# Graph attention layer on one core: the attention weights in a PSUM bank, the projection in one PSUM bank

## The chip, the cores and the metric

The kernel runs on one core of a Trainium2 chip. The metric is the device time of one execution in microseconds (us); less is better. A core has TensorE (PE, matrix products), VectorE (DVE), ScalarE (ACT), GpSimd (POOL) and SyncE (SP). They work in parallel, each through its own queue of instructions, in order, and meet only at semaphores. SBUF is the working memory. PSUM is a small second memory of eight banks into which PE writes, and which DVE and ACT can read and write too.

## The reference

One layer of a graph transformer over 2048 nodes with 256 features and 8 heads. A node attends to its neighbours by the adjacency matrix, and to itself.

```python
mask = adj.astype(jnp.float32) + jnp.eye(n, dtype=jnp.float32)
q = (h @ Wq.T + bq).reshape(n, N_HEADS, D_K)      # k and v alike
scores = jnp.einsum('nhd,mhd->hnm', q, k) / jnp.sqrt(jnp.float32(D_K))
scores = jnp.where(mask[None, :, :] == 0, jnp.float32(-1000000000.0), scores)
attn = jax.nn.softmax(scores, axis=-1)
ctx = jnp.einsum('hnm,mhd->nhd', attn, v).reshape(n, D_MODEL)
attn_out = ctx @ Wo.T + bo
h1 = _layer_norm(h + attn_out, ln1_g, ln1_b)
ff = jax.nn.relu(h1 @ W1.T + b1) @ W2.T + b2
h2 = _layer_norm(h1 + ff, ln2_g, ln2_b)
```

The adjacency has about four ones in a row of 2048, so the kernel treats it as sparse.

## The kernel before

The nodes are cut into 16 tiles of 128 (one node per partition). At first PE makes keys, values and queries of all tiles; keys and values go to a table in HBM (`kv_table`). DVE scans each row of the adjacency for the first eight column numbers of neighbours (`scan`, L1008). POOL then fetches, tile by tile, seven rows of the table for every node with indirect DMAs, one for each neighbour slot (`gather`, `rows_of`, L446); slot eight is the node's own row and is loaded by SP. The tiles' rows live in a ring of three buffers, `gath`: tile t may be fetched only when tile t-3 has been used up (`open_gather` waits for `weighed`).

The nodes with eight or more neighbours are collected on the way into a seventeenth item, the "long" one, which has up to sixteen slots. It comes at place 15, between tiles 14 and 15. Its preparation stands in POOL's queue among the gathers: `long_own` after tile 12 (the adjacency row and x of each long node), `long_first` in two halves after tiles 13 and 14, `long_rest` (eight more) ahead of tile 15. DVE scans those rows once more (`scan_long`, L1186) after item 11.

DVE's work for an item p, in the order of its queue: `products` (L1068, gathered keys times query, 128x2048), `scores` (L1075, their sums), mask, maximum, shift, then a scan of a later tile in the items 0 to 7, three tiny steps of the layer norms (`roots`, L1139 to L1145) that wait for ACT's `guess` of the item before, `sums`, `inverse`, `weights` (L1110: exponentials times the inverse of their sum, 128x64, into `wts`), `weigh` (L1119: gathered values times `wts`, 128x2048, into `pv`), and `ln2_out` (L1154).

PE's work in its round p: `residual_1(p)` (x, transposed, starts the sum in the projection's bank), `sum_slots(p)` (L594, sums `pv` over the slots), a quarter of the feed-forward layer of item p-1 (L612), `project(p)` (L602), the other three quarters, `second_layer(p-1)` (L625, waits for ACT's `hid`), and `turn_norm(p)` (L633), which waits for `normed`: that ACT has normalized item p out of the projection's bank. ACT's queue has `exponent(p+1)` ahead of `relu(p-1)` (L824), so the `hid` that PE waits for stands behind DVE's scores of two items later.

The projection's bank is 0 or 2 in turn (`wo_bank`). Banks 0 to 3 hold the queries' products at first (`q_done` counts their copies).

Of the kernel before, what the change touches and what calls it, by code (L numbers as in the profile page):

```python
# [11 lines left out]
ACT = mybir.ActivationFunctionType  # L12
AX = mybir.AxisListType

P = 128
N = 2048
D = 256
H = 8
DK = D // H
FF = 1024  # L20
T = N // P
# [6 lines left out]
WIDE = 2 * SLOTS  # L28
# [20 lines left out]
def tile_of(p):  # L49

    return p if p < LONG else None if p == LONG else p - 1
# [6 lines left out]
def build(nc, x, x_t, adj, w_kvq, bias_row, w_o, w_1, b_1, w_2, ln_rows, ln1_columns, out):  # L58
    kv_table = nc.dram_tensor("kv_table", (N, 2 * D), F32).ap()
    with ExitStack() as ctx:  # L60
        def sb(name, shape, dt=F32):
            return ctx.enter_context(nc.sbuf_tensor(name, shape, dt))

        def sem(name):
            return ctx.enter_context(nc.semaphore(name))
# [40 lines left out]
        pv = sb("pv", [P, 2, SLOTS, D])  # L106
        sc = sb("sc", [P, WIDE, H])
        ex = sb("ex", [P, WIDE, H])
        wts = sb("wts", [P, WIDE, H])
        mx = sb("mx", [P, H])  # L110
        lsum = sb("lsum", [P, H])
        rinv = sb("rinv", [P, H])
# [3 lines left out]
        xn = sb("xn", [P, D])  # L116
# [11 lines left out]
        rstd = sb("rstd", [P, 2, 2])  # L128
# [5 lines left out]
        shift1 = sb("shift1", [P, 2])  # L134
# [50 lines left out]

        psum = ctx.enter_context(nc.psum_tensor("psum", [P, 8, 512], F32))
        bank = [psum[:, b] for b in range(8)]
        KV_BANK, CTX_BANK, TURN_BANK, FF1_BANK, FF2_BANK = 4, 1, 3, 4, 6


        kv_weights_in = sem("kv_weights_in")
# [24 lines left out]
        q_done = sem("q_done")  # L216
# [38 lines left out]
        normed = sem("normed")  # L255
# [269 lines left out]
        def _(pe):  # L525
# [5 lines left out]
            def add_turned(dst, src):  # L531
                for k in range(KD):
                    mm(dst[:, bass.ts(k, P)], src[:, k], eye[:], is_transpose=True, start=k == 0, stop=False, skip_group_check=True)

            def add_row_sum(dst, src, alone):
                for k in range(KD):
                    last = mm(dst, src[:, k], ones[:, 0:1], start=alone and k == 0, stop=alone and k == KD - 1, skip_group_check=True)  # L537
                return last
# [26 lines left out]
                last.then_inc(q_product, 1)  # L565

            def wo_bank(p):
                return bank[2 * (p % 2)][:, 0:D + 1]

            def fold_b2():  # L570
                for f in range(FB):
# [2 lines left out]
                last.then_inc(b2_folded, 1)  # L574

            def residual_1(p):
                if p >= 2:
                    pe.wait_ge(normed, p - 1)
                t = tile_of(p)
                if t is None:  # L580
                    pe.wait_ge(long_x_biased, 1)
                add_turned(wo_bank(p), xt[:, t] if t is not None else long_xt)
                if t is None:
                    add_row_sum(wo_bank(p)[:, D:D + 1], long_xt, False)
# [14 lines left out]
            def project(p):  # L599
                pe.wait_ge(ctx_copied, p + 1)  # L600
                for k in range(KD):
                    last = mm(wo_bank(p), ctx_t[:, k], wo[:, k], start=False, stop=k == KD - 1, skip_group_check=True)  # L602
                last.then_inc(wo_done, 1)
# [67 lines left out]
            for p in range(ITEMS + 1):  # L671
                if p < ITEMS:
                    residual_1(p)
                    sum_slots(p)
# [100 lines left out]
        def _(act):  # L775
            af = nc.scalar.activation
# [59 lines left out]
            def row_squares(p, n, bank_of_rows, done):  # L836
                u = (p + 1) % 2
                af(spare_squares[:, n], bank_of_rows[:, 0:D], ACT.Square, bias=minus_mean[:, u, n:n + 1],  # L838
                   accum_out=sumsq[:, u, n:n + 1]).then_inc(done, 1)

            def spread_1(p):
                rows = bank[2 * (p % 2)]
                mean = minus_mean[:, (p + 1) % 2, 0:1]
                t = tile_of(p)
                act.wait_ge(wo_done, p + 1)
                if t is not None:
                    af(mean, rows[:, D:D + 1], ACT.Identity, bias=x_mean[:, t:t + 1], scale=-1.0 / D).then_inc(mean1_ready, 1)
                else:
                    af(mean, rows[:, D:D + 1], ACT.Copy, scale=-1.0 / D).then_inc(mean1_ready, 1)
                act.wait_ge(mean1_ready, p + 1)  # L850
                if p >= 1:
                    act.wait_ge(sumsq1_ready, p)
                row_squares(p, 0, rows, sumsq1_ready)
# [24 lines left out]
            def normalize(p):  # L878
                u = (p + 1) % 2
                act.wait_ge(rstd_ready, p + 1)  # L880
                af(shift1[:, u:u + 1], minus_mean[:, u, 0:1], ACT.Copy, scale=rstd[:, u, 0:1]).then_inc(shift1_ready, 1)
                act.wait_ge(shift1_ready, p + 1)
                if p >= 1:
                    act.wait_ge(h1_turned, p)
                af(xn[:], bank[2 * (p % 2)][:, 0:D], ACT.Identity, bias=shift1[:, u:u + 1], scale=rstd[:, u, 0:1]).then_inc(normed, 1)

            def h1_copy(p):
                act.wait_ge(h1_turned, p + 1)
# [34 lines left out]
            for j in range(ITEMS + 2):  # L923
# [8 lines left out]
                if 0 <= j - 1 < ITEMS:  # L932
                    spread_1(j - 1)
# [19 lines left out]
                if 0 <= j - 1 < ITEMS:  # L953
                    normalize(j - 1)
# [25 lines left out]
        def _(dve):  # L980
# [70 lines left out]
            def width(p):  # L1051
                return SLOTS if tile_of(p) is not None else WIDE
# [53 lines left out]

            def weights(p):
                dve.wait_ge(inverse_ready, p + 1)
                n = width(p)
                v.tensor_tensor(wts[:, 0:n], ex[:, 0:n], rinv[:].unsqueeze(1).to_broadcast([P, n, H]), ALU.mult).then_inc(weights_ready, 1)  # L1110

# [104 lines left out]
            for j in range(ITEMS + 3):  # L1216
# [18 lines left out]
                if now:  # L1235
                    sums(j)
                    inverse(j)
                    weights(j)
                    weigh(j)
# [125 lines left out]
```

## Time and profile before

| | us |
|---|---|
| median of 3 runs | 311.59 (310.09 to 312.73) |
| profiled execution, its own time | 309.32 |
| span of the profiled execution, first to last instruction | 307.1 |
| PE busy | 253.6 (83%) |
| DVE busy | 232.4 (76%) |
| POOL busy | 197.6 (64%) |
| ACT busy | 156.1 (51%) |

All times of rows count from the start of the span. A busy share is a mean over stages that have different limits; so the views by stage and in order of time say more than this table.

### The profile page before, as it was taken

Reading aid. Unit: us, or ns where it says so; the run is one execution under the profiler, and the core shown is the slowest. Engines: PE = TensorE matmul, PEld = TensorE weight load, DVE = VectorE, ACT = ScalarE, POOL = GpSimd, SP = SyncE. Lnnn points to the kernel's source line nnn. Section 1 sums busy time; section 2 is a strip of 40 time slices with the busy share of each in tenths; the row PEclk is TensorE's granted clock in tenths of the full one; section 3 lists DMA queues with packets and bytes.
Section 4 is the critical chain, followed back from the end, with each engine's and each line's share of the span. In section 5 each row is a group of like instructions: output and inputs, shape, how many; then the busy total and the mean of one; then the engine's idle time right before and its main releaser. Section 6 shows DMA issues by size and latency. Waiting matters only on the chain.

```text
span 307.1 us, 4770 instructions
## 1 busy us (share of the span) xinstructions
PE 253.6 (83%) x1548; PEld 217.0 (71%) x1548; DVE 232.4 (76%) x345; ACT 156.1 (51%) x470; POOL 197.6 (64%) x154
## 2 busy tenths in 40 slices
PE   2999999939479998978989998990999770999880
PEld 1444578929378897877979897990899660899770
DVE  0696961599899999999999999959966929963111
ACT  1054345035477785776846546641564632355651
POOL 6570047887888888788888888888887878100011
PEclk9999999557599999999999999997799996699995
DMA  7999969998879774444535324361544214100000
GB/s 235 350 401 402 356 206 347 374 386 307 279 234 270 239 237 105 126 109 100 157 111 146 98 95 132 92 249 46 158 141 116 74 32 121 28 2 20 17 17 16
DMA packets 31528, 53.23 MB, mean 173 GB/s; under 512 B 6953, under 2 KB 12717, under 8 KB 31387
## 3 DMA queue, kind: packets, MB, share of 16 engines
q1 hardware_dynamic: 18248, 28.20, 27.7%
q0 software_dynamic: 10528, 19.98, 21.9%
q10 hardware_dynamic: 2726, 4.73, 4.1%
q8 instruction: 13, 0.21, 0.3%
q14 instruction: 13, 0.11, 0.1%
HBM read 61.49 MB, written 6.42 MB: 221 GB/s over the span
## 4 chain that ended last, share of the span: by engine, by line
PE 33%; DVE 31%; POOL 15%; issue 13%; DMA 3%; ACT 2%; POOLq 1%; DVEq 0%; ACTq 0%
PE psum L549 10%; DVE sc L1075 7%; DVE prod L1068 7%; POOL gath L446 7%; POOL adj_ring L446 7%; PE psum L625 6%; DVE idx L1008 5%; PE psum L564 5%; PE psum L537 4%; PE psum L612 4%; PE psum L594 3%; DVE pv L1119 2%; DMA xt<-in_x_t_dram 2%; DVE outs L1154 1%; PE psum L602 1%
## 5 line engine op out<-in xcount | busy, mean ns | idle before, releaser
L446 POOL DMA_INDIRECT gath<-kv_table,idx x112 | 154.4, 1379 | 54.7 <-issue 54.7
L625 PE MATMUL psum<-w,hid 128*128 128x256 f32 x272 | 67.5, 405 | 22.1 <-ACT hid L824 22.1
L625 PEld LDWEIGHTS psum<-w,hid 128*128 128x128 f32 x272 | 53.8, 203 | 31.5 <-ACT hid L824 23.6
L612 PE MATMUL psum<-h_t,w 128*128 128x128 f32 x544 | 67.3, 276 | 0.9 <-ACT h_t L892 0.9
L612 PEld LDWEIGHTS psum<-h_t,w 128*128 128x128 f32 x544 | 65.0, 192 | 2.1 <-ACT h_t L892 1.1
L594 PE MATMUL psum<-eye,pv 128*128 128x128 f32 x288 | 37.6, 289 | 12.8 <-DVE pv L1119 12.8
L594 PEld LDWEIGHTS psum<-eye,pv 128*128 128x128 f32 x288 | 34.7, 151 | 14.7 <-issue 9.1
L793 ACT ACTIVATE squares<-adj_ring,minus_half 128x2048 f16<-128x2048 int32 x16 | 32.0, 1997 | 23.0 <-DVE stage L1001 17.7
L1068 DVE TENSOR_TENSOR prod<-gath,q 128x2048 f32<-128x2048 f32 x16 | 36.6, 2290 | 6.9 <-DMA gath<-kv_table,idx 6.9
L1075 DVE TENSOR_REDUCE sc<-prod 128x64 f32<-128x2048 f32 x18 | 41.1, 2286 | 0.6
L1119 DVE TENSOR_TENSOR pv<-gath,wts 128x2048 f32<-128x2048 f32 x16 | 36.7, 2292 | 1.9 <-DVE wts L1110 0.5
L824 ACT ACTIVATE hid<-psum,b_fold 128x128 f32<-128x128 f32 x136 | 37.2, 374 | 1.5 <-PE psum L612 1.4
L1008 DVE FIND_INDEX8 idx<-needles,adj_ring 128x8 uint32<-128x2056 int32 x16 | 36.6, 2293 | 0.0
L549 PE MATMUL psum<-wkvq,xt 128*128 128x512 f32 x64 | 30.0, 632 | 5.9 <-DMA xt<-in_x_t_dram 5.9
L892 ACT ACTIVATE h_t<-psum,h_shift,ln_cols 128x128 f32<-128x128 f32 x34 | 13.7, 453 | 29.8 <-PE psum L633 29.8
L549 PEld LDWEIGHTS psum<-wkvq,xt 128*128 128x128 f32 x64 | 12.8, 203 | 22.3 <-issue 15.5
L486 POOL DMA_INDIRECT out_dram<-long_out,long_ids x1 | 1.0, 1006 | 32.8 <-issue 32.8
L1128 DVE SCALAR_TENSOR_TENSOR half<-psum,minus_mean,ln 128x256 f32<-128x256 f32 x17 | 8.1, 479 | 15.5 <-ACT spare_squares L838 15.3
L602 PE MATMUL psum<-wo,ctx_t 128*128 128x257 f32 x68 | 18.6, 398 | 0.0
L817 ACT ACTIVATE ctx_t<-psum 128x256 f32<-128x256 f32 x17 | 6.5, 384 | 20.4 <-PE psum L594 20.4
L830 ACT ACTIVATE ex<-sc 128x64 f32<-128x64 f32 (+1 forms) x17 | 4.3, 253 | 24.5 <-DVE sc L1097 24.5
L838 ACT ACTIVATE spare_squares<-psum,minus_mean 128x256 bf16<-128x256 f32 x34 | 16.1, 473 | 1.1
(135 smaller groups left out, 302.2 us busy)
## 6 DMA issues: line engine op xcount, KB each, us to landing
adj_ring<-in_adj_dram SPq DMA_DIRECT2D x64, 256.0 KB, 8.5
kv_table<-stage ACTq DMA_DIRECT2D x16, 256.0 KB, 5.6
gath<-kv_table SPq DMA_DIRECT2D x16, 256.0 KB, 3.3
w<-in_w_dram SPq DMA_DIRECT2D x2, 1024.0 KB, 10.4
out_dram<-outs SPq DMA_DIRECT2D x15, 128.0 KB, 3.0
gath<-kv_table,idx POOLq DMA_INDIRECT x112, 3.9
xt<-in_x_t_dram SPq DMA_DIRECT2D x3, 512.0 KB, 9.5
wkvq<-in_w_kvq_dram SPq DMA_DIRECT2D x1, 512.0 KB, 4.7
```

Of the source, the lines that this page charges most:

```text
L446: pool.indirect_dma_start(dst, None, table, bass.IndirectOffsetOnAxis(ap=ids, axis=0), bounds_check=N - 1, oob_is_err=False).then_inc(done ...
L549: last = mm(b, xt[:, t, k], wkvq[:, k, 0:2 * D], start=k == 0, stop=k == KD - 1)
L594: last = mm(bank[CTX_BANK][:, bass.ts(k, P)], pv[:, a, s, bass.ts(k, P)], eye[:], is_transpose=True, start=k == 0 and a == parts[0] and s ...
L602: last = mm(wo_bank(p), ctx_t[:, k], wo[:, k], start=False, stop=k == KD - 1, skip_group_check=True)
L612: last = mm(bank[FF1_BANK + f // HALF_FB][:, bass.ts(f % HALF_FB, P)], w1[:, k, bass.ts(f, P)], h1_t[:, k], start=f % HALF_FB == 0 and k = ...
L625: last = mm(dst, hid[:, f], w2[:, f], start=False, stop=f == FB - 1, skip_group_check=True)
L793: af(squares[:], adj_ring[:, r, 0:N], ACT.Square, bias=minus_half[:, 0:1], accum_out=plain[:, t:t + 1]).then_inc(checked, 1)
L824: last = af(hid[:, f], bank[FF1_BANK + f // HALF_FB][:, bass.ts(f % HALF_FB, P)], ACT.Relu, bias=b1_fold[:, f:f + 1])
L1008: v.max_index(idx[:, t], needles[:], adj_ring[:, r]).then_inc(scanned, 1)
L1068: v.tensor_tensor(prod[:], keys(p, a)[:, :, 0:D], rows.unsqueeze(1).to_broadcast([P, SLOTS, D]), ALU.mult).then_inc(prods_ready, 1)
L1075: v.tensor_reduce(sc[:, a * SLOTS:(a + 1) * SLOTS].rearrange("p s h -> p (s h)"), prod[:].rearrange("p s (h d) -> p (s h) d", d=DK), AX.X, ...
L1119: last = v.tensor_tensor(pv[:, home].rearrange("p s (h d) -> p s h d", d=DK), keys(p, a)[:, :, D:2 * D].rearrange("p s (h d) -> p s h d", ...
```

## The change

The tile `wts` goes from SBUF to PSUM bank 2 (128 columns of it), so `weights` writes PSUM and `weigh` has one input in SBUF (the gathered values) and one in PSUM. The projection, which used banks 0 and 2 in turn, uses bank 0 alone; therefore `residual_1(p)` waits for `normed` of item p-1 in place of p-2. The first `weights` also waits for all copies of queries (bank 2 was one of theirs).

```diff
-        wts = sb("wts", [P, WIDE, H])
...
-        KV_BANK, CTX_BANK, TURN_BANK, FF1_BANK, FF2_BANK = 4, 1, 3, 4, 6
+        KV_BANK, WO_BANK, CTX_BANK, WTS_BANK, TURN_BANK, FF1_BANK, FF2_BANK = 4, 0, 1, 2, 3, 4, 6
+        wts = bank[WTS_BANK][:, 0:WIDE * H].rearrange("p (s h) -> p s h", h=H)
...
             def wo_bank(p):
-                return bank[2 * (p % 2)][:, 0:D + 1]
+                return bank[WO_BANK][:, 0:D + 1]
...
             def residual_1(p):
-                if p >= 2:
-                    pe.wait_ge(normed, p - 1)
+                if p >= 1:
+                    pe.wait_ge(normed, p)
...
             def spread_1(p):
-                rows = bank[2 * (p % 2)]
+                rows = bank[WO_BANK]
...
-                af(xn[:], bank[2 * (p % 2)][:, 0:D], ACT.Identity, bias=shift1[:, u:u + 1], scale=rstd[:, u, 0:1]).then_inc(normed, 1)
+                af(xn[:], bank[WO_BANK][:, 0:D], ACT.Identity, bias=shift1[:, u:u + 1], scale=rstd[:, u, 0:1]).then_inc(normed, 1)
...
             def weights(p):
                 dve.wait_ge(inverse_ready, p + 1)
+                if p == 0:
+                    dve.wait_ge(q_done, T)
```

No instruction changes its place. On PE one more wait appears. The rows are PE's queue at the turn from round 0 to round 1: `xn` is the normalized item, `xt` the input that starts the next projection.

```order
 L633 MATMUL psum<-eye,xn 128x128 [waits normed]
 L633 MATMUL psum<-eye,xn 128x128
-L533 MATMUL psum<-eye,xt 128x128 x2
+L533 MATMUL psum<-eye,xt 128x128 [waits normed]
+L533 MATMUL psum<-eye,xt 128x128
 L594 MATMUL psum<-eye,pv 128x128 [waits weighed,ctx_copied]
 L594 MATMUL psum<-eye,pv 128x128 x15
```

The new wait at L533 stands right behind L633, whose own wait is for the same count of the same semaphore.

## Rows read from the trace of the kernel before

**Rows 1.** The chain that ended last, share of the span by engine (page).
```profile
PE 33%; DVE 31%; POOL 15%; issue 13%; DMA 3%; ACT 2%; POOLq 1%; DVEq 0%; ACTq 0%
```

**Rows 2.** Stages: length, busy (x count) of PE, PEld, DVE, ACT, POOL; clock; DMA.
```profile
105.43:163.12 57.69, 51.09 (x363) 47.00 (x363) 55.44 (x79) 40.03 (x125) 47.63 (x34) 1.00 0.50 138
...
199.59:253.69 54.10, 42.50 (x293) 39.03 (x292) 38.32 (x58) 24.74 (x89) 44.34 (x33) 0.94 0.40 117
...
260.31:267.00 6.69, 6.69 (x18) 5.38 (x19) 6.48 (x10) 2.22 (x8) 1.48 (x2) 0.55 0.11 27
```

**Rows 3.** Timeline, DVE, items 3 and 4: start, length, instruction [idle before].
```profile
105.43 2.29 DVE L1119 TENSOR_TENSOR pv<-gath,wts 128x2048 f32<-128x2048 f32 x1
...
108.03 2.28 DVE L1068 TENSOR_TENSOR prod<-gath,q 128x2048 f32<-128x2048 f32 x1
110.35 2.29 DVE L1075 TENSOR_REDUCE sc<-prod 128x64 f32<-128x2048 f32 x1
```

**Rows 4.** Timeline, POOL, the same stretch: three gathers in a row.
```profile
106.07 2.52 POOL L446 DMA_INDIRECT gath<-kv_table,idx  x1 [0.30 <-issue]
108.90 2.29 POOL L446 DMA_INDIRECT gath<-kv_table,idx  x1 [0.31 <-issue]
111.49 1.00 POOL L446 DMA_INDIRECT gath<-kv_table,idx  x1 [0.30 <-issue]
```

**Rows 5.** Timeline, POOL, 163 to 252: gathers begun under a pv; the last of the long item.
```profile
163.44 2.83 POOL L446 DMA_INDIRECT gath<-kv_table,idx  x1 [0.30 <-issue]
...
175.04 2.84 POOL L446 DMA_INDIRECT gath<-kv_table,idx  x1 [0.30 <-issue]
...
187.10 2.85 POOL L446 DMA_INDIRECT gath<-kv_table,idx  x1 [0.30 <-issue]
...
198.05 2.01 POOL L446 DMA_INDIRECT long_x<-in_x_dram,long_ids  x1 [0.30 <-issue]
...
215.79 2.84 POOL L446 DMA_INDIRECT adj_ring<-kv_table,long_ids  x1 [0.30 <-issue]
...
228.06 2.22 POOL L446 DMA_INDIRECT gath<-kv_table,idx  x1 [0.30 <-issue]
...
240.61 2.83 POOL L446 DMA_INDIRECT adj_ring<-kv_table,rest_ids  x1 [0.31 <-issue]
...
250.25 1.00 POOL L446 DMA_INDIRECT adj_ring<-kv_table,long_ids  x1 [0.30 <-issue]
```

**Rows 6.** Timeline, DVE, 199 to 266: instructions that waited for gathers, and two of the long item.
```profile
202.57 2.35 DVE L1186 SCALAR_TENSOR_TENSOR adj_ring<-col_no,long_code,adj_ring 128x2048 int32<-128x2048 f16 x1 [2.98 <-DMA adj_ring<-in_adj_dram,long_ids]
...
233.15 2.36 DVE L1068 TENSOR_TENSOR prod<-gath,q 128x2048 f32<-128x2048 f32 x1 [3.35 <-DMA gath<-kv_table,idx]
...
242.89 2.28 DVE L1068 TENSOR_TENSOR prod<-adj_ring,long_q 128x2048 f32<-128x2048 f32 x1
...
253.69 2.29 DVE L1068 TENSOR_TENSOR prod<-adj_ring,long_q 128x2048 f32<-128x2048 f32 x1 [6.20 <-DMA adj_ring<-kv_table,long_ids]
...
261.17 4.49 DVE L1119 TENSOR_TENSOR pv<-adj_ring,wts 128x2048 f32<-128x2048 f32 x2
```

**Rows 7.** Timeline, PE, 214 to 271: groups of matmuls [idle before them].
```profile
214.70 5.61 PE L625 MATMUL psum<-w,hid 128*128 128x256 f32 x16 [7.43 <-ACT hid L824]
...
240.36 3.72 PE L625 MATMUL psum<-w,hid 128*128 128x256 f32 x16 [1.71 <-ACT hid L824]
...
244.35 1.91 PE L594 MATMUL psum<-eye,pv 128*128 128x128 f32 x16
...
260.31 6.69 PE L625 MATMUL psum<-w,hid 128*128 128x256 f32 x16 [9.07 <-ACT hid L824]
...
267.63 3.69 PE L594 MATMUL psum<-eye,pv 128*128 128x128 f32 x32
```

**Rows 8.** Groups by line: DVE with a PSUM input, and its twin with SBUF alone.
```profile
L1128 DVE SCALAR_TENSOR_TENSOR half<-psum,minus_mean,ln 128x256 f32<-128x256 f32 x17 | 8.1, 479 | 15.5 <-ACT spare_squares L838 15.3 <-issue 0.2
L1154 DVE SCALAR_TENSOR_TENSOR outs<-half,rstd,ln 128x256 f32<-128x256 f32 x16 | 7.7, 479 | 0.2
```

## The prediction

> **What bounds the kernel now.** I read the chain of work that ended last first: PE and DVE share most of it, and POOL has 15% and "issue" 13% [rows 1]. In the chain in order of time, nearly all of POOL's part and most of "issue" (the pause between two gathers) lie in one stretch, the last third before the tail. So the question differs by stage, and I went on with the table of stages and the timelines.
>
> From 105 to 163 us DVE is busy 55.44 of 57.69 us: DVE sets the pace [rows 2]. From 199.59 to 253.69 it is busy only 38.32 of 54.10 [rows 2], and three of its idle pieces end when gathered rows land: 2.98 us ahead of the scan of the long rows, 3.35 ahead of the products of tile 14, 6.20 ahead of the long item's second half, 12.53 together [rows 6]. POOL never rests there: gather follows gather after 0.30 us [rows 5]. In this stage POOL is the bound, and the three idle pieces are what a faster POOL can win.
>
> Now why POOL is slow. A gather takes 1.00 us, one every 1.30 [rows 4]. Some take 2 to 3 us. The gather at 106.07 began under the pv multiplication of 105.43 (ends 107.72) and ended at 108.59, 0.87 after it. The next, at 108.90, began under the products of 108.03 (end 110.31) and ended at 111.19, again 0.88 later [rows 3, 4]. The third, at 111.49, lies wholly under the reduction of 110.35, which reads one tensor, and took 1.00. So a multiplication that reads two SBUF tensors holds up a gather that starts under it until 0.87 us after its end; a one-tensor instruction doesn't.
>
> **The change part by part.** *Weights in PSUM.* The pv multiplication then reads one tensor from SBUF and one from PSUM. I take it to be like the one-tensor reduction: no gather held. The trace has no gather that starts under an instruction with this mix, so the other bound is that nothing changes; that is the first rival. The products (L1068) still read two SBUF tensors and still hold gathers.
>
> The Trainium skill bears on this in SBUF — State Buffer, section "Who interferes with whom". It says that a DVE instruction with two SBUF inputs contends with a GpSimd instruction that reads SBUF, and one with a single SBUF input does not; by that the hold goes. But the same section also infers that a tensor_tensor leaves the making of DMA descriptors alone, because it takes only the shared read interface; by that pv would hold no gather now and the sum would be 0. Here the trace differs: 2.52 and 2.29 in place of 1.00 [rows 4].
>
> Where is it worth something? Not before 156 us. There POOL is at the limit of its ring: the gathers of tile t need the values of tile t-3, so POOL, made faster, would only stand at `open_gather` until that pv is done, and then meet the products that follow 0.31 us later (107.72 to 108.03 [rows 3]). Its first gather after these ends at the same time as now. DVE sets the pace there and never waits for a gather, so the gain is 0.
>
> From 163 us on items have no scan, DVE is quicker, and POOL falls behind its ring; from there every us counts until the last gather of the long item, 250.25 to 251.25 [rows 5]. Seven gathers in this stretch began under a pv: 2.83, 2.84, 2.85, 2.01, 2.84, 2.22, 2.83, together 18.42; at 1.00 each they would take 7.00. That is 11.42 us less [rows 5]. Some comes back, because gathers that pass a pv meet the next products at another phase. Counted the other way: between the start of a pv and the end of the products behind it (4.88 us [rows 3]) two gathers get through now and three then, so one more per item, 7 x 1.30 = 9.1. I walked POOL's queue from 163.44 with the rule above (1.30 per gather; end of a two-SBUF multiplication plus 0.87), moving DVE along. Checkpoints: the adjacency rows of the long nodes are issued 5.2 us earlier, so DVE's 2.98 is gone; tile 14 is complete 9.4 earlier, so the 3.35 is gone too; the last long gather ends at 240.4 in place of 251.25: 10.8 us. I take 10.8, bounds 9.1 and 11.4.
>
> DVE starts the long item's second half 2.44 us after that gather's end (253.69 less 251.25 [rows 5, 6]), so at 242.8 in place of 253.69. Is DVE there by itself? Its first half stood at 242.89 after the first two waits; without these 6.3, but with about 0.6 more of waiting for ACT's `guess` (PE's rounds move up less than DVE), it starts at 237.2, and with 4.6 us for it and its reduction DVE is ready at 241.8. So POOL is still last, by 1 us: 10.9 us gained at this point.
>
> *PE behind it.* PE sat idle 9.07 us for `hid`, which hangs on this item's scores through ACT's queue, and then its 16 matmuls took 6.69 us at a granted clock of 0.55 [rows 2, 7]; the same 16 took 3.72 after an idle piece of 1.71 [rows 7]. That is the lower of the two levels, 1.2 GHz, after an idle stretch. The sum over slots then began at 267.63, though the long item's pv had ended at 265.66 [rows 6, 7]: 2.0 us late. In the changed kernel PE's earlier rounds move up about 4.7 us (the sum of item 14, 244.35 now [rows 7], comes at 239.6, held by PE's own work), while `hid` moves up 10.9. So the idle piece shrinks from 9.07 to about 2.9. Idle 7.43 and 9.07 were both followed by slow matmuls, idle 1.71 was not [rows 7]. 2.9 is nearer to 1.71, so I take full speed, 2.4 GHz. Then the sum waits for pv alone and starts at 254.9: 12.7 us earlier. With slow matmuls it stays 10.9 (10.2 if the earlier slow group at 214.70 speeds up and leaves a longer idle piece). Behind it the tail is PE's and ACT's own chain and moves along unchanged.
>
> *Edits costed at nothing.* One projection bank: the new wait of `residual_1` stands in PE's queue right behind L633, which waits for the same `normed`; it is met when PE gets there. That cover is the order in PE's queue; were `residual_1` put ahead of L633, ACT's whole layer norm would show in each round. The wait for all query copies at item 0 is met: ACT's later work for that item comes after them in its queue. PSUM operands: the two DVE twins, one reading PSUM and one SBUF alone, both average 479 ns [rows 8], so pv stays at 2.29. DVE writing PSUM has no row; the small `weights` is 128x64, and I take no change. Above, 0.1 us on each of 12 items on DVE's pace would be 1.2.
>
> The skill's VectorE: DVE Perf Modes, section "The TRN2 errata — SBUF-src ops pay a fixed extra latency per instruction", gives DVE 62 cycles more with a PSUM source, an estimate of 0.065 us, 0.8 over 12 items; rows 8 show no such difference.
>
> **Sum.** Against the profiled execution, 309.32 us (span 307.1 and 2.2 around it): 10.9 at the long item's second half (10.8 by POOL's walk, rounded at the landing), 1.8 more by PE's late sum, 12.7 in all, 296.6. That execution lies 2.27 below the median of the runs shown (311.59), so the median to expect is 298.9. Own bounds: gains of 9.1 to 14 (with DVE itself last, and both slow groups of PE gone), 297.6 to 302.5.
>
> **The rivals.**
> 1. *The hold stays*, since the instruction has two tensor inputs wherever they lie. For: no row shows the mix. Against: all that is seen held lies under two SBUF inputs. The time is then unchanged, 311.6.
> 2. *PE becomes the bound.* PE is busy 42.50 of 54.10 us in the POOL stage [rows 2], so it has little to give. If it fell to the lower clock in the rounds that now follow closer, 3.0 us for each L625 group (6.69 less 3.72 [rows 7]) over two rounds would cost 6 and the clock gain would be lost: 12.7 less 1.8 less 6 leaves 5, 306.6. Against: idle pieces get shorter.
> 3. *Slower: pv is slow with a PSUM operand*, read 32 times over per element. Twelve pv up to 199 us lie on DVE's pace, so the gain is eaten at 12.7 / 12 = 1.1 us each; at half rate (2.29 more) it is 27.5 less 12.7, slower by 15, 326. For: no row shows a repeated read from PSUM. Against: the twins' 479 ns.
>
> **Chances.** Forecast 0.74, PE bound 0.08, hold stays 0.12, slower 0.06. A difference of about 1% (3.1 us) is what a measurement of this kernel can tell from no change. Faster 0.82, same 0.12, slower 0.06. Range: the forecast's bounds with the runs' spread (1.5 below), reaching up to most of rival 2: 296 to 306.
>
> **What would show it.** Gathers under the pv multiplication at 1.00 us, and those under the products still up to about 3; the mean of L446's gathers near 1.23 in place of 1.379; DVE's waits of 2.98 and 3.35 gone and the 6.20 down to about 1; the idle piece of PE ahead of L625 near 260 short, with the clock full after it; the stage 105 to 163 as long as now. It would be wrong if the gathers still took 2.8 us under pv, if pv or `weights` got longer, or if POOL's gain turned into PE idle or slow time.

## Result and profile after

The changed kernel took 297.4 us in the median of 4 runs (295.95 to 299.79), against 311.17 (310.09 to 312.73) for the kernel before: ratio 0.9574, 95% interval 0.9517 to 0.9631. The forecast was 298.9. The ratios here and below compare only runs in the faster of two states, while a median is over all runs, so a ratio is not the quotient of two medians. The profiled execution took 295.95 us with a span of 294.2; before it was 309.32 and 307.1, so its span is 12.9 shorter.

The chain of work that ended last, share of the span by engine (page), answers to [rows 1]. POOL's share fell from 15% to 10%, PE's grew from 33% to 37%.

```profile
PE 37%; DVE 32%; issue 12%; POOL 10%; DMA 3%; ACT 3%; POOLq 0%; DVEq 0%; ACTq 0%
```

The stages of the changed kernel (columns as in [rows 2]). The first stretch is cut at the same two times as in [rows 2], and DVE is as busy in it; from the pv that opens it to the one that ends it (105.55 to 162.91) it is 57.36 us, before 57.69. The second starts at the same time as in [rows 2] and is cut at 242.00, 0.12 ahead of the point where it ends there, DVE's start on the long item's second half (242.12): 42.53 us to that point in place of 54.10, while DVE's work in it is nearly the same (37.78 for 38.32). The third is the last L625 group of matmuls ahead of the long item's sum; its clock is 0.68.

```profile
105.43:163.12 57.69, 51.43 (x365) 47.31 (x364) 55.68 (x80) 40.37 (x126) 41.49 (x34) 1.00 0.50 139
...
199.59:242.00 42.41, 38.05 (x263) 35.29 (x262) 37.78 (x57) 23.41 (x84) 34.17 (x28) 0.96 0.42 112
...
248.73:254.14 5.41, 5.41 (x18) 4.44 (x19) 5.24 (x6) 2.22 (x8) 1.49 (x2) 0.68 0.12 29
```

Timeline of POOL (start, length, instruction [idle before]), against [rows 4, 5]. Gathers that start under a pv multiplication take 1.00 us (106.19, 163.22, 197.71). A gather that starts under the products of 108.15 still takes 2.62. Ahead of that one POOL waits 1.50 us for pv: it stands at its ring limit. The last long gather ends at 239.73, not 251.25.

```profile
106.19 0.99 POOL L446 DMA_INDIRECT gath<-kv_table,idx  x1 [0.30 <-issue]
108.68 2.62 POOL L446 DMA_INDIRECT gath<-kv_table,idx  x1 [1.50 <-DVE pv L1121]
...
163.22 1.00 POOL L446 DMA_INDIRECT gath<-kv_table,idx  x1 [0.30 <-issue]
...
197.71 1.00 POOL L446 DMA_INDIRECT gath<-kv_table,idx  x1 [0.30 <-issue]
...
237.33 2.40 POOL L446 DMA_INDIRECT adj_ring<-kv_table,long_ids  x1 [0.31 <-issue]
```

Timeline of DVE, against [rows 3, 6]. The scan of 199.16 and the products of 226.06 start without an idle piece (before 2.98 and 3.35); the second half of the long item waits 0.94 in place of 6.20.

```profile
105.55 2.29 DVE L1121 TENSOR_TENSOR pv<-gath,psum 128x2048 f32<-128x2048 f32 x1
108.15 2.28 DVE L1068 TENSOR_TENSOR prod<-gath,q 128x2048 f32<-128x2048 f32 x1
...
196.56 2.29 DVE L1121 TENSOR_TENSOR pv<-gath,psum 128x2048 f32<-128x2048 f32 x1
199.16 2.34 DVE L1188 SCALAR_TENSOR_TENSOR adj_ring<-col_no,long_code,adj_ring 128x2048 int32<-128x2048 f16 x1
...
226.06 2.29 DVE L1068 TENSOR_TENSOR prod<-gath,q 128x2048 f32<-128x2048 f32 x1
...
238.89 2.29 DVE L1075 TENSOR_REDUCE sc<-prod 128x64 f32<-128x2048 f32 x1
242.12 2.29 DVE L1068 TENSOR_TENSOR prod<-adj_ring,long_q 128x2048 f32<-128x2048 f32 x1 [0.94 <-DMA adj_ring<-kv_table,long_ids]
...
249.60 4.48 DVE L1121 TENSOR_TENSOR pv<-adj_ring,psum 128x2048 f32<-128x2048 f32 x2
```

Timeline of PE, against [rows 7]. The long item's sum (L594, 32 matmuls) starts at 254.78, before at 267.63: 12.85 earlier. What follows is as long as it was: 294.2 less 254.78 is 39.42, 307.1 less 267.63 is 39.47.

```profile
211.28 5.41 PE L625 MATMUL psum<-w,hid 128*128 128x256 f32 x16 [4.36 <-ACT hid L824]
...
248.73 5.41 PE L625 MATMUL psum<-w,hid 128*128 128x256 f32 x16 [3.10 <-ACT hid L824]
...
254.78 3.69 PE L594 MATMUL psum<-eye,pv 128*128 128x128 f32 x32
```

Groups by line (busy, mean ns of one, idle before): the mean gather is 1210 ns; pv and the small `weights`, now with PSUM, take 2288 and 232 ns.

```profile
L446 POOL DMA_INDIRECT gath<-kv_table,idx x112 | 135.6, 1210 | 64.1 <-issue 52.7
...
L1121 DVE TENSOR_TENSOR pv<-gath,psum 128x2048 f32<-128x2048 f32 x16 | 36.6, 2288 | 1.5
...
L1112 DVE TENSOR_TENSOR psum<-ex,rinv 128x64 f32<-128x64 f32 x16 | 3.7, 232 | 0.6
```

### The profile page after: what moved, and what is told of

Read it like the earlier page. It is cut to its first block, busy times and chain, and to the rows that moved or that the text cites. A ratio compares the mean times of both kernels' runs of the same rounds, so it can differ in the third digit from the quotient of the medians.

```text
span 294.2 us, 4771 instructions
## 1 busy us (share of the span) xinstructions
PE 251.9 (86%) x1548; PEld 215.8 (73%) x1548; DVE 232.2 (79%) x345; ACT 156.1 (53%) x470; POOL 176.7 (60%) x154
## 4 chain that ended last, share of the span: by engine, by line
PE 37%; DVE 32%; issue 12%; POOL 10%; DMA 3%; ACT 3%; POOLq 0%; DVEq 0%; ACTq 0%
PE psum L549 10%; DVE sc L1075 8%; DVE prod L1068 8%; PE psum L625 7%; POOL adj_ring L446 6%; DVE idx L1008 6%; PE psum L564 5%; PE psum L612 4%; PE psum L537 4%; PE psum L594 4%; POOL gath L446 4%; DVE pv L1121 3%; DMA xt<-in_x_t_dram 2%; DMA adj_ring<-kv_table,long_ids 2%; PE psum L602 2%
## 5 line engine op out<-in xcount | busy, mean ns | idle before, releaser
L446 POOL DMA_INDIRECT gath<-kv_table,idx x112 | 135.6, 1210 | 64.1 <-issue 52.7
L625 PE MATMUL psum<-w,hid 128*128 128x256 f32 x272 | 65.9, 398 | 11.3 <-ACT hid L824 11.3
L625 PEld LDWEIGHTS psum<-w,hid 128*128 128x128 f32 x272 | 52.6, 198 | 20.1 <-ACT hid L824 12.5
L594 PE MATMUL psum<-eye,pv 128*128 128x128 f32 x288 | 37.6, 289 | 12.5 <-DVE pv L1121 12.5
L594 PEld LDWEIGHTS psum<-eye,pv 128*128 128x128 f32 x288 | 34.7, 151 | 14.3 <-issue 8.7
L1121 DVE TENSOR_TENSOR pv<-gath,psum 128x2048 f32<-128x2048 f32 x16 | 36.6, 2288 | 1.5
L564 PE MATMUL psum<-wkvq,xt 128*128 128x256 f32 x64 | 15.7, 378 | 0.0
```

What stands on the lines that cost most here:

```text
L446: pool.indirect_dma_start(dst, None, table, bass.IndirectOffsetOnAxis(ap=ids, axis=0), bounds_check=N - 1, oob_is_err=False).then_inc(done ...
L564: last = mm(b, xt[:, t, k], wkvq[:, k, 2 * D:3 * D], start=False, stop=k == KD - 1, skip_group_check=True)
L594: last = mm(bank[CTX_BANK][:, bass.ts(k, P)], pv[:, a, s, bass.ts(k, P)], eye[:], is_transpose=True, start=k == 0 and a == parts[0] and s ...
L625: last = mm(dst, hid[:, f], w2[:, f], start=False, stop=f == FB - 1, skip_group_check=True)
L1121: last = v.tensor_tensor(pv[:, home].rearrange("p s (h d) -> p s h d", d=DK), keys(p, a)[:, :, D:2 * D].rearrange("p s (h d) -> p s h d", ...
```

## The experiments

The start of the kernel differs between executions: the last pv ahead of the long scan begins between 196.5 and 200.4 us in the traces below (204.6 in e4, which has more work for DVE ahead of it). So beside the ratio to the kernel before I compare a distance inside one trace, from the start of that pv to the start of the long item's sum on PE. It is called **the late stage** here: 70.73 us before (267.63 less 196.90), 58.22 after (254.78 less 196.56). Diffs are against the changed kernel where nothing else is said.

| kernel | ratio to before, interval | late stage, us |
|---|---|---|
| changed kernel | 0.9574 [0.9517, 0.9631] | 58.22 |
| e1 weights in SBUF, one projection bank | 0.9987 [0.9941, 1.0034] | 68.86 |
| e2 PSUM weights early only | 0.9978 [0.9928, 1.0027] | 71.75 |
| e3 PSUM weights late only | 0.9567 [0.9482, 0.9652] | 58.88 |
| e4 query row in PSUM too (two runs) | 0.9741 [0.9677, 0.9805] | 58.32 |
| e5 PE kept busy, misplaced | 0.9936 [0.9885, 0.9986] | 65.15 |
| e6 before, PE kept busy, misplaced | 1.0539 [1.0463, 1.0615] | 76.13 |
| e7 PE kept busy | 0.9617 [0.9555, 0.9679] | 60.30 |
| e8 before, PE kept busy | 1.0004 [0.9956, 1.0052] | 70.20 |
| e9 query row in PSUM, items 13 to 15 | 0.9568 [0.9495, 0.9640] | 58.57 |
| e10 e7 and e9 together | 0.9522 [0.9464, 0.9581] | 55.67 |
| e11 changed kernel again | 0.9609 [0.9543, 0.9675] | 59.29 |
| e12 e10 again | 0.9500 [0.9434, 0.9566] | 55.66 |

The late stage differs between executions too. The changed kernel has 58.22 in its first profile and 59.29 in e11's, and e3, whose code is the same there, 58.88. PE's group of 16 matmuls behind an idle piece of 4.36 or 4.37 us took 5.41, 6.52 and 6.04 in these three. So a difference of about 1 us between two profiles shows nothing by itself.

**e1_proj_only: one part of the change alone.** The single projection bank stays, the weights go back to SBUF.

```diff
+        wts = sb("wts", [P, WIDE, H])
...
-        wts = bank[WTS_BANK][:, 0:WIDE * H].rearrange("p (s h) -> p s h", h=H)
```

> Only the projection moves to one PSUM bank; the attention weights stay in SBUF. The hold theory (a multiplication that reads two SBUF tensors holds up a gather begun under it): no change, 311 us; seven gathers from 163 us on still take 2.0 to 2.9 us under the pv multiplication, and DVE's waits of about 3.0, 3.4 and 6.2 us for gathered rows are there. The rival, that the projection's bank matters (one bank in use less, another wait on PE): a part of the 13 us gained would show here, 300 to 308 us, or a loss through PE's new wait, over 314 us.

309.92 us, ratio 0.9987: no gain, so the gain belongs to the weights. (Its late stage, 68.86, is 1.87 shorter than before, of which 1.58 is PE's slow group ahead of the sum: 5.11 us in place of 6.69.) In POOL's timeline a gather under a pv takes 2.85 us, as in [rows 5]:

```profile
163.56 2.85 POOL L446 DMA_INDIRECT gath<-kv_table,idx  x1 [0.30 <-issue]
```

and in DVE's the long item's second half waits 6.12, for the 6.20 of [rows 6]:

```profile
253.41 2.29 DVE L1068 TENSOR_TENSOR prod<-adj_ring,long_q 128x2048 f32<-128x2048 f32 x1 [6.12 <-DMA adj_ring<-kv_table,long_ids]
```

**e2_early and e3_late: in which stage it counts.** Two tiles of weights, one in SBUF and one in PSUM; e2 uses PSUM for the items that still carry scans (p below `SCANNED_BY`, which ends near 156 us), e3 for those behind (p >= SCANNED_BY in the same line).

```diff
+            def wts_of(p):
+                return wts_psum if p < SCANNED_BY else wts_sbuf
...
```

> The changed kernel, but only the items 0 to 7 take their weights from PSUM; from item 8 on they lie in SBUF. The stage theory (DVE sets the pace up to about 160 us, POOL stands at its ring there): gathers under pv take 1.00 us up to 156 us and POOL waits at its ring, but the time is that of before, 311 us. The rival, that every gather set free counts, wherever it is: 8 of the 16 pv are freed, so about half of the gain, 304 to 305 us.

> The changed kernel, but only the items from 8 on take their weights from PSUM; 0 to 7 have them in SBUF. The stage theory: all of the gain, 297 to 298 us, with the last gather of the long item ending near 240 us. The rival, that every gather set free counts: about half of the gain, 304 to 305 us.

e2: 310.87, ratio 0.9978. e3: 298.46, ratio 0.9567. The early items are worth nothing and the late ones carry all of it. POOL's timeline in e2: with PSUM weights, at 144.26, POOL has stood 1.50 us at the ring, for pv, and then meets the products and takes 2.62; with SBUF weights, at 163.03, it takes 2.84.

```profile
144.26 2.62 POOL L447 DMA_INDIRECT gath<-kv_table,idx  x1 [1.50 <-DVE pv L1125]
...
163.03 2.84 POOL L447 DMA_INDIRECT gath<-kv_table,idx  x1 [0.30 <-issue]
```

In e2's list of waits (total us, count, longest) DVE still waits 7.5 for rows of the long item:

```profile
DVE prod L1069 <- DMA adj_ring<-kv_table,long_ids: 7.5, 1, 7.5
```

In e3 the hold is there early (2.50) and costs nothing, and the last long gather ends at 240.70 (timeline of POOL):

```profile
142.28 2.50 POOL L447 DMA_INDIRECT gath<-kv_table,idx  x1 [0.30 <-issue]
...
238.31 2.39 POOL L447 DMA_INDIRECT adj_ring<-kv_table,long_ids  x1 [0.30 <-issue]
```

Its late group on PE takes 5.41 behind an idle piece of 3.12, as in the changed kernel.

**e4_q_psum: take the other hold away as well.** Per item DVE copies the query row (128x256) to the bank of the weights, and the products read it there.

```diff
+        q_row = bank[WTS_BANK][:, WIDE * H:WIDE * H + D]
...
+                v.tensor_copy(q_row, q[:, t] if t is not None else long_q[:]).then_inc(q_staged, 1)
...
-                    rows = q[:, t]
+                    rows = q_row
```

> The changed kernel, and DVE first copies the item's query row (128x256) into the same PSUM bank, so that the products too read one SBUF tensor and one from PSUM. The hold theory: no gather at all is held under pv or the products, all near 1.00 us (those under the scan of the long rows and the one-hot, which read two SBUF tensors still, about 2 to 3); the copy costs DVE about 0.4 us per item, where DVE sets the pace some 14 items, so 302 to 303 us, or 300 if the freed gathers give some back. The rival, that pv alone was able to hold gathers, or that it is any 2.29 us multiplication whatever its inputs: gathers under the products still take up to 3 us.

303.91 us. The mean gather falls to 1017 ns (groups by line), since the products hold none now, and POOL has 34.2 us of waits for pv, that is, at the ring. The copies take 6.7 us of DVE, which sets the pace early, and the kernel is slower than the changed one; the late stage, 58.32, is no shorter.

```profile
L448 POOL DMA_INDIRECT gath<-kv_table,idx x112 | 113.9, 1017 | 86.1 <-issue 51.9 <-DVE pv L1136 34.2
...
L1064 DVE COPY psum<-q 128x256 f32<-128x256 f32 x16 | 6.7, 421 | 0.0
```

Two instructions that read two SBUF tensors still hold a gather each: the comparison that makes `onehot` (at 183.01), under which one takes 2.83, and the long scan. The scan runs from 207.21 to 209.56, and the gather of 207.34 ends at 210.43, 0.87 after it. Timeline of POOL, then of DVE:

```profile
207.34 3.09 POOL L448 DMA_INDIRECT adj_ring<-kv_table,long_ids  x1 [0.31 <-issue]
```

```profile
207.21 2.35 DVE L1203 SCALAR_TENSOR_TENSOR adj_ring<-col_no,long_code,adj_ring 128x2048 int32<-128x2048 f16 x1
```

**e5_pe_busy and e6_before_busy: PE kept at work, misplaced.** These were to measure what PE's slow groups cost, by matmuls in its idle pieces, in the changed kernel (e5, below) and in the kernel before (e6, with {11: 28, 14: 36}).

```diff
+KEEP = {11: 16, 14: 12}
...
+                for n in range(KEEP.get(p, 0)):
+                    mm(bank[FF2_BANK + p % 2][:, D:2 * D], w1[:, 0, 0:P], w2[:, 0], start=False, stop=False, skip_group_check=True)
```

> The changed kernel with idle matmuls added (their sums go to unused columns) where PE waits 4.36 us ahead of the second layer of item 11 (16 of them) and 3.10 us ahead of that of item 14 (12 of them). If PE's idle pieces are what lowers its clock: both groups of 16 matmuls, now 5.41 us each, take about 3.6; PE is ready for the long item's sum ahead of its pv, so that sum starts 0.6 us earlier, and DVE's wait of 1.66 us for ACT in item 13 goes: 0.6 to 1.5 us less, 296 to 297 us. The rival, that something else slows these groups (the data they wait for): they stay at 5.4 us and the time stays at 297.4 us.

> The kernel before with idle matmuls added in the same two places (28 and 36 of them, in its pieces of 7.43 and 9.07 us). POOL theory with the clock as a second term: the late sum of the long item (267.63 us, 2.0 us after its pv) starts right behind pv, 1.9 us gained, 309.3 us; DVE's waits for gathers stay. The rival, that PE's clock was the larger part of the gain: 5 us or more less, 306 us or below.

310.72 us (ratio 0.9936) and 328.51 (1.0539). I had put them a round too late, and each fp32 matmul is recorded as two: in e5 sixteen stand as x32 and take 7.07 us in a round where PE had no idle piece, while the group behind the 4.36 idle stays slow (6.71; timeline of PE). So the expectations could not be met and the runs say nothing of the clock's price. They do show that PE has little slack there: e5's first sixteen add 7.07 us of work, and its late stage (65.15, which is 265.50 less 200.35) is 5.9 to 6.9 longer than in the two profiles of the changed kernel. In e6 the first 28 add 12.25 us and the late stage grows by 5.40 (76.13, which is 272.94 less 196.81): in the kernel before, about half of the added work lay in idle time. The other matmuls of both stand behind the long item's sum.

```profile
215.08 6.71 PE L628 MATMUL psum<-w,hid 128*128 128x256 f32 x16 [4.36 <-ACT hid L827]
...
228.69 7.07 PE L624 MATMUL psum<-w 128*128 128x256 f32 x32
...
259.99 3.72 PE L628 MATMUL psum<-w,hid 128*128 128x256 f32 x16 [2.35 <-ACT hid L827]
```

The same view of e6 has a second finding. An idle piece of 2.38 was followed there by a slow group, 2.35 in e5 by a fast one.

```profile
266.95 5.36 PE L628 MATMUL psum<-w,hid 128*128 128x256 f32 x16 [2.38 <-ACT hid L827]
```

**e7_pe_busy and e8_before_busy: the same, in the right rounds.** e7 is on the changed kernel; e8, on the kernel before, has {10: 16, 13: 19}.

```diff
+KEEP = {10: 9, 13: 6}
```

> The changed kernel with idle matmuls in PE's idle pieces ahead of the second layers of items 10 and 13 (9 and 6 of them; each is two passes of 0.22 us, so 4.0 us in the piece of 4.36 and 2.7 in that of 3.10; the run before had them one round too late and twice as many). If the idle pieces are what lowers the clock: both groups of 16 matmuls, 5.41 us in the changed kernel, take 3.6 to 3.8; the long item's sum starts right behind its pv (0.6 us), and DVE's wait of 1.66 us for ACT in item 13 goes. 0.6 to 1 us less, since POOL's last gather bounds the rest: 296.5 us, hardly clear of noise. The rival, that these groups are slow for another reason: 5.4 us still, 297.4 us.

> The kernel before with the same idle matmuls (16 and 19, for its idle pieces of 7.43 and 9.07 us). POOL theory with the clock as a second term: both groups take about 3.7 us (5.61 and 6.69 now), the long item's sum starts right behind its pv, 2.0 us gained, 309 us; DVE's waits for gathered rows of 3.0, 3.4 and 6.2 us stay or grow. The rival, that PE's clock was the larger part of the gain: 5 us or more gained, 306 us or below.

e7: 299.3 us, ratio 0.9617, no gain. The first group is fast now (3.72), but the second is slow again (6.61) behind an idle piece of 3.07 (timeline of PE):

```profile
211.81 3.72 PE L628 MATMUL psum<-w,hid 128*128 128x256 f32 x16 [0.47 <-ACT hid L827]
...
250.14 6.61 PE L628 MATMUL psum<-w,hid 128*128 128x256 f32 x16 [3.07 <-ACT hid L827]
```

since DVE waits 3.49 for the last long gather in place of 0.94. Counted from the start of the late stage, DVE is ready 1.67 us earlier than in the changed kernel, and that gather ends 0.94 later (44.11 for 43.17): the gathers meet DVE's products at other points, and the one held under the products of tile 14 takes 2.90 where it took 1.90. Timeline of DVE:

```profile
243.52 2.29 DVE L1071 TENSOR_TENSOR prod<-adj_ring,long_q 128x2048 f32<-128x2048 f32 x1 [3.49 <-DMA adj_ring<-kv_table,long_ids]
```

e8: 311.66, ratio 1.0004. The late group gets fast (3.72), but DVE's waits for gathers grow to 5.84 and 7.30 (3.35 and 6.20 in [rows 6]). I had expected 2 us from the clock alone; while POOL is the bound it is worth nothing that shows. Timeline of DVE:

```profile
236.28 2.29 DVE L1071 TENSOR_TENSOR prod<-gath,q 128x2048 f32<-128x2048 f32 x1 [5.84 <-DMA gath<-kv_table,idx]
...
257.85 2.29 DVE L1071 TENSOR_TENSOR prod<-adj_ring,long_q 128x2048 f32<-128x2048 f32 x1 [7.30 <-DMA adj_ring<-kv_table,long_ids]
```

**e9_q_late: e4's edit for the items 13 to 15 only.** The early items, where DVE sets the pace, have no copies then.

```diff
+Q_IN_PSUM = (13, 14, 15)
...
+                if p in Q_IN_PSUM and a == 0:
+                    stage_q(p)
```

> The changed kernel, and for the items 13, 14 and 15 alone DVE copies the query row into the PSUM bank (0.42 us each), so that their products hold no gather. POOL still sets the long item's second half by 0.94 us in the changed kernel. Hold theory: the two gathers of 1.90 and 2.40 us there take 1.00, the last gather of the long item ends 1.4 to 2.3 us earlier and the wait of 0.94 us goes; the copies of items 13 and 15 cost up to 0.84: 0 to 0.5 us gained, the same within noise. The rival, that POOL is no longer what ends last there: 0.8 to 1.3 us lost by the copies.

297.91 us, ratio 0.9568: the same as the changed kernel. The last long gather takes 0.99 and DVE waits for none (timeline of POOL):

```profile
237.52 0.99 POOL L449 DMA_INDIRECT adj_ring<-kv_table,long_ids  x1 [0.30 <-issue]
```

But PE's first group takes 6.62 behind an idle piece of 4.37 (timeline of PE):

```profile
214.27 6.62 PE L628 MATMUL psum<-w,hid 128*128 128x256 f32 x16 [4.37 <-ACT hid L827]
...
252.60 3.72 PE L628 MATMUL psum<-w,hid 128*128 128x256 f32 x16 [2.76 <-ACT hid L827]
```

and DVE waits 2.40 for ACT's `guess` of that round. In the first profile of the changed kernel these were 5.41 and 1.66, but 6.52 and 2.66 in e11's, so they are not the work of this edit. The late stage is 0.35 longer than in the first and 0.72 shorter than in e11's: no gain is shown. Timeline of DVE:

```profile
226.34 0.16 DVE L1154 SCALAR_TENSOR_TENSOR newton<-sumsq,guess 128x2 f32<-128x2 f32 x1 [2.40 <-ACT guess L879]
```

**e10_both, and e12_both_again beside e11_after_again: both bounds taken away.** e10 and e12 are e7's and e9's edits together; e11 is the changed kernel once more, on the same chip as e12.

> The two edits of the runs before together: idle matmuls for PE, query rows in PSUM for the items 13 to 15. If POOL and PE's clock are the last two bounds of this stage: the 1.66 us wait for ACT and the 0.94 us wait for gathers both go, the sum of the long item starts 1 to 2.5 us earlier, 295 to 296.5 us. If DVE and PE's rounds already bound the stage without them: 297.4 us or a little more.

> The changed kernel once more, as the yardstick for the next run on the same chip: 297 to 298 us, a ratio of 0.955 to 0.960 to the kernel before; from the pv of item 11 to the long item's sum about 58.2 us, as in its first profile.

> The version with both edits (idle matmuls for PE, query rows of the items 13 to 15 in PSUM) once more, beside the changed kernel on the same chip. If what its profile shows holds (55.67 us from the pv of item 11 to the long item's sum, against 58.22 in the changed kernel): 2 to 2.6 us below the changed kernel, a ratio of 0.947 to 0.952 to the kernel before. If that profile was a chance of one execution: the same as the changed kernel within 1 us.

e10: 296.55 us, ratio 0.9522. Both of PE's groups of 16 (L625 in the changed kernel, L631 here) are fast (3.72 at 213.95 and at 249.39), no gather is waited for, and the sum comes right behind pv: the late stage is 55.67 (254.90 less 199.23). In it PE is busy 54.01 us, at full clock (6.8 of them the added matmuls), and DVE 53.67. Timeline of DVE, then of PE, then the stage (columns as in [rows 2]):

```profile
199.23 2.29 DVE L1137 TENSOR_TENSOR pv<-gath,psum 128x2048 f32<-128x2048 f32 x1
...
242.77 2.29 DVE L1084 TENSOR_TENSOR prod<-adj_ring,psum 128x2048 f32<-128x2048 f32 x1
```

```profile
249.39 3.72 PE L631 MATMUL psum<-w,hid 128*128 128x256 f32 x16 [0.18 <-ACT hid L830]
...
254.90 3.68 PE L598 MATMUL psum<-eye,pv 128*128 128x128 f32 x32 [1.01 <-DVE pv L1137]
```

```profile
199.23:254.90 55.67, 54.01 (x361) 49.49 (x359) 53.67 (x77) 31.12 (x113) 37.73 (x35) 1.00 0.40 114
```

e12 gives 55.66 again, 296.63 us and ratio 0.9500 [0.9434, 0.9566]; e11 beside it 299.94 and 0.9609 [0.9543, 0.9675], above the 297 to 298 that were expected. The late stage of both is shorter by 2.55 us than in the first profile of the changed kernel, and by 3.6 than in e11's (59.29; 300.37 us, the second longest of its six executions), where PE's first group is slower behind the same idle piece (timeline of PE in e11):

```profile
214.55 6.52 PE L625 MATMUL psum<-w,hid 128*128 128x256 f32 x16 [4.36 <-ACT hid L824]
```

In whole times the medians of e11 and e12 are 3.3 us apart, but the intervals overlap a little, so a version that beats the changed kernel is likely and not established.

## Why the prediction was right or wrong

The forecast of 298.9 lies 1.5 above the measured 297.4, and the main mechanism is shown. One of its steps failed, and that the sum came so close is in part luck.

- **No hold under PSUM weights: right.** The gathers under pv take 1.00, and the mean came to 1210 ns where 1.23 us were forecast. e1 shows that the weights alone do it. The rule of the Trainium skill (SBUF — State Buffer, "Who interferes with whom") on two SBUF inputs is borne out by this and by e4. Its inference that a tensor_tensor leaves descriptor making alone does not free these gathers: pv in e1 holds one for 2.85. A gather here also reads its row numbers (`idx`) from SBUF, so the runs do not tell which of its steps is held.
- **Nothing before 156 us, all of it behind: right.** POOL waits 1.50 at the ring and then meets the products; e2 and e3 show both halves.
- **10.8 us on POOL's queue: right to 0.7.** The last long gather ended at 239.73 (forecast 240.4), the second half started at 242.12 (242.8), DVE itself was ready at 241.18 (241.8). The checkpoints were off by more at the start: the adjacency rows of the long nodes were issued 7.41 us earlier (189.34, before 196.75), not 5.2, but that gather took 2.84 under products and ended 5.57 earlier. The term of 10.9 measured 11.57 (253.69 less 242.12). Of this 0.34 lies ahead of the late stage (196.90 less 196.56) and fits one pause of DVE: in the kernel before it stood 0.46 us ahead of one pv, which e1, with its weights in SBUF too, does not show. Timeline of DVE, kernel before:

```profile
129.63 2.29 DVE L1119 TENSOR_TENSOR pv<-gath,wts 128x2048 f32<-128x2048 f32 x1 [0.46 <-DVE wts L1110]
```

- **PSUM operands at no cost: right.** pv 2288 ns against 2.29 us, and 232 ns for `weights`. The rival of the slow pv falls with that.
- **`residual_1`'s wait and the single bank: right**, by e1.
- **PE at full speed behind an idle piece of 2.9 us: wrong.** The idle piece was sized well (3.10), but the 16 matmuls took 5.41 at a granted clock of 0.68, not 3.7. The sum therefore started at 254.78, 0.70 behind pv's end (249.60 and 4.48 is 254.08), where I had it at once. The step chose by the nearest idle length in [rows 7], 1.71. Other traces show that this can't be read from the length of the idle piece: 2.35 was followed by 3.72 (e5) but 2.38 by 5.36 (e6), and 2.76 by 3.72 in e9 but by 5.41 in e4. The forecast of 10.9 and 1.8 became 11.57 and 1.27 (1.97 late before, 0.70 now): this miss and the larger first term nearly cancel. Nor was the 1.97 a fixed cost of the kernel before: in e1 and e2, where the weights of the late items lie in SBUF too, the sum starts 0.39 and 1.63 behind pv's end. Timeline of PE in e4:

```profile
256.87 5.41 PE L627 MATMUL psum<-w,hid 128*128 128x256 f32 x16 [2.76 <-ACT hid L826]
```

- **Rival "PE becomes the bound".** It did not set the time as priced (306.6), yet PE is nearer to being the bound than its 0.08 said: e5 shows PE with little slack, and e7 and e9 show the two bounds side by side. With either taken away no gain is seen; with both away (e10, e12) the late stage gives 2.55 to 3.6 us more.

One thing stays open: what, beside the length of an idle piece, decides PE's clock behind it. It is not the program alone, as the changed kernel gave 5.41 and, in e11, 6.52 behind the same 4.36.

## What to carry to other kernels

Where indirect gathers are issued by GpSimd and some take two or three times the usual, look which DVE instruction lies over them; if it reads two SBUF tensors, putting its small operand in PSUM frees the gathers at no cost in the instruction. It pays only where the engine that uses the rows waits for them, as DVE did for 2.98, 3.35 and 6.20 us [rows 6], so look in the timeline for that first. That the gathering engine never rests is not enough: from 106 to 113 us [rows 4] POOL's gathers followed each other after 0.30 too, and e2 shows that freeing them there is worth nothing. When a wait goes, the next bound may be only about 1 us away, and then removing two together can show what neither does alone.

## What was not expected of the hardware

- The end of a held gather is 0.87 us behind the DVE instruction over it in the places worked out: pv and products before [rows 3, 4], products after (108.15 and 2.28 is 110.43; the gather ends at 111.30), and the SCALAR_TENSOR_TENSOR scan in e4.
- A copy of 128x256 from SBUF to PSUM took 421 ns on DVE (e4), and a multiplication of 128x2048 that reads one operand from PSUM took the same as with both in SBUF, 2288 ns and 2.29 us [rows 3].
- A mean granted clock of 0.68 (the group of 5.41 us) is not a level of its own. In the changed kernel the clock was still full in the idle piece ahead of that group (1.00 from 247.00 to 248.73), fell after its first matmuls to 0.50, the lower level of 1.2 GHz, and was full again from 253.25 on. In e7 it fell within the idle piece (0.50 from 249.30), and the group of 6.61 stood at 0.50 from its first matmul to 255.39. So the length of such a group depends on where in it the clock changes (columns as in [rows 2]; changed kernel, then e7):

```profile
248.73:249.50 0.77, 0.77 (x3) 0.72 (x4) 0.70 (x3) 0.77 (x4) 0.49 (x1) 0.91 0.35 104
249.50:252.50 3.00, 3.00 (x8) 2.36 (x7) 2.90 (x2) 1.45 (x5) 1.00 (x1) 0.50 0.13 25
...
253.25:254.14 0.89, 0.89 (x7) 0.74 (x6) 0.89 (x2) 0.00 (x0) 0.00 (x0) 1.00 0.00 0
```

```profile
250.14:255.39 5.25, 5.25 (x12) 4.21 (x13) 5.08 (x5) 2.22 (x8) 1.48 (x2) 0.50 0.12 32
```
